# Which queue loads the key and query weights, and how the first third of the context is signalled

### What is the reference?

```python
def _L0_xattn_ref(x, content_embeddings, Wq, bq, Wk, bk, Wv, bv, Wo, bo):
    queries = x @ Wq.T + bq
    keys = content_embeddings @ Wk.T + bk
    values = content_embeddings @ Wv.T + bv
    scale = 1.0 / jnp.sqrt(jnp.asarray(C, x.dtype))
    attn = softmax(einsum('bqc,bkc->bqk', queries, keys) * scale)
    out = x + einsum('bqk,bkc->bqc', attn, values)
    return out @ Wo.T + bo
...
x = x + tanh(g_xattn[0]) * _L0_xattn_ref(layernorm(x), ctx_1024, ...)
x = x + tanh(g_ffn[0]) * _L0_ffn_ref(layernorm(x), Wg, bg, W1, W2)   # top 2 of 8 experts
```

### What was edited?

The loads of Wk and Wq move from SyncE's queue to ScalarE's, ahead of bq and bk there. The first four context tiles are still loaded by two transfers of two tiles, but each raises a semaphore of its own, so that the transposes of group 0 wait for the first of them alone and those of group 1 for the second.

```diff
-            for n in range(0, third, 2):
-                sp.dma_start(ctx_nat[:, n:n + 2, :], full[:, n:n + 2, :]).then_inc(ld["ctx0"], 16)
-            sp.dma_start(wk[:], Wk.rearrange("(a p) d -> p a d", p=P)).then_inc(ld["wkq"], 16)
-            sp.dma_start(wq[:, :, 0:D], Wq.rearrange("(a p) d -> p a d", p=P)).then_inc(ld["wkq"], 16)
+            sp.dma_start(ctx_nat[:, 0:2, :], full[:, 0:2, :]).then_inc(ld["ctx0"], 16)
+            sp.dma_start(ctx_nat[:, 2:third, :], full[:, 2:third, :]).then_inc(ld["ctx0b"], 16)
...
-                piece, count_of = ((("ctx0", 32),) * 2 + (("ctx1", 16),) * 2 + (("ctx2", 32),) * 3)[g]
+                piece, count_of = ((("ctx0", 16), ("ctx0b", 16)) + (("ctx1", 16),) * 2 + (("ctx2", 32),) * 3)[g]
...
+                act.dma_start(wk[:], Wk.rearrange("(a p) d -> p a d", p=P)).then_inc(ld["wkq"], 16)
+                act.dma_start(wq[:, :, 0:D], Wq.rearrange("(a p) d -> p a d", p=P)).then_inc(ld["wkq"], 16)
                 act.dma_start(wq[:, :, D], column(bq)).then_inc(ld["bq"], 16)
                 act.dma_start(bk_col[:], column(bk)).then_inc(ld["bk"], 16)
```

More of the change, by code:

```diff
@@ L176, in flamingo_layer @@
         B = bank("B")
-        ld = {n: sem("ld_" + n) for n in ("wkq", "bq", "bk", "ctx0", "ctx1", "ctx2", "wo", "wv", "bvo", "gates",
+        ld = {n: sem("ld_" + n) for n in ("wkq", "bq", "bk", "ctx0", "ctx0b", "ctx1", "ctx2", "wo", "wv", "bvo", "gates",
                                           "x0", "x1", "w1", "w2", "wg")}
```

### What does the profiler show before the change?

One profiled execution on the slowest core, in us unless ns is written; L12 is line 12 of the kernel. 1 busy time (PEld: TensorE's weight loads), 2 busy tenths in 40 slices (PEclk: granted clock), 3 DMA queues, 4 the chain that ended last, 5 costly groups with the idle time before them and its releaser, 6 DMA issues.

```text
span 281.3 us, 6413 instructions
## 1 busy us (share of the span) xinstructions
PE 275.7 (98%) x2061; PEld 269.9 (96%) x2061; DVE 185.9 (66%) x667; ACT 134.9 (48%) x304; POOL 51.9 (18%) x120
## 2 busy tenths in 40 slices
PE   6999999999999999999999999999999999999995
PEld 6998999999999999999999999999999999999994
DVE  0788587494584864946748558476475677777774
ACT  1666286344434534445335343453347565555540
POOL 1021076110101101101011010110050242222221
PEclk9999999999999999999999999999999999999999
DMA  7980000000000000000000000000000000000012
GB/s 197 370 265 3 0 2 1 2 1 3 0 0 2 0 0 0 0 0 0 0 0 0 0 0 0 0 1 0 0 0 2 0 3 37 37 37 37 37 38 77
DMA packets 7215, 8.14 MB, mean 29 GB/s; under 512 B 3670, under 2 KB 5536, under 8 KB 6944
## 3 DMA queue, kind: packets, MB, share of 16 engines
q1 hardware_dynamic: 6656, 7.95, 8.4%
q10 hardware_dynamic: 544, 0.00, 0.1%
HBM read 5.85 MB, written 2.10 MB: 28 GB/s over the span
## 4 chain that ended last, share of the span: by engine, by line
PE 97%; DMA 2%; issue 0%; DVE 0%; ACT 0%; SPq 0%
PE A L434 13%; PE A L436 13%; PE A L435 13%; PE S L434 12%; PE S L436 12%; PE S L435 12%; PE T L558 8%; PE T L703 2%; DMA ctx_nat<-in_ctx 2%; PE S L448 1%; PE B L682 1%; PE B L519 1%; PE T L464 1%; PE T L436 1%; PE T L435 1%; PE T L434 1%
## 5 line engine op out<-in xcount | busy, mean ns | idle before, releaser
L866 ACT ACTIVATE pT_hi<-T 128x512 fp32r<-128x512 f32 x64 | 33.1, 517 | 78.6 <-PE T L558 78.6
L434 PE MATMUL A<-VO_hi,pT_hi 128*128 128x256 f32 (+1 forms) x208 | 59.9, 288 | 0.0
L435 PE MATMUL A<-VO_lo,pT_hi 128*128 128x256 f32 (+1 forms) x208 | 58.5, 281 | 0.0
L436 PE MATMUL A<-VO_hi,pT_lo 128*128 128x256 f32 (+1 forms) x208 | 58.5, 281 | 0.0
L434 PE MATMUL S<-KQ_hi,xnT_hi 128*128 128x402 f32 (+1 forms) x128 | 47.9, 374 | 0.0
L436 PE MATMUL S<-KQ_hi,xnT_lo 128*128 128x402 f32 (+1 forms) x128 | 44.1, 345 | 0.0
L435 PE MATMUL S<-KQ_lo,xnT_hi 128*128 128x402 f32 (+1 forms) x128 | 44.0, 344 | 0.0
L1090 DVE TENSOR_TENSOR pT_lo<-T,pT_hi 128x512 fp32r<-128x512 f32 x64 | 37.2, 581 | 6.0 <-ACT pT_hi L866 5.0
L1074 DVE CUSTOM_DVE_ANT_0 probs<-S,key_bias 128x402 f32<-128x402 f32 x64 | 36.5, 570 | 4.2 <-PE S L436 3.0
L435 PEld LDWEIGHTS A<-VO_lo,pT_hi 128*128 128x128 f32 (+1 forms) x208 | 39.3, 189 | 0.0
L436 PEld LDWEIGHTS A<-VO_hi,pT_lo 128*128 128x128 f32 (+1 forms) x208 | 39.2, 189 | 0.0
(11 more groups left out here) (187 smaller groups left out, 597.0 us busy)
## 6 DMA issues: line engine op xcount, KB each, us to landing
X<-in_x SPq DMA_DIRECT2D x2, 1024.0 KB, 9.1
out<-X SPq DMA_DIRECT2D x7, 256.0 KB, 2.0
ctx_nat<-in_ctx SPq DMA_DIRECT2D x2, 512.0 KB, 5.9
ctx_nat<-in_ctx SPq DMA_DIRECT2D x2, 256.0 KB, 3.9
w<-in_L_ffn_W SPq DMA_DIRECT2D x1, 512.0 KB, 11.8
w<-in_L_ffn_W SPq DMA_DIRECT2D x2, 256.0 KB, 10.7
wk<-in_L_xattn_Wk SPq DMA_DIRECT2D x1, 256.0 KB, 4.8
wq<-in_L_xattn_Wq SPq DMA_DIRECT2D x1, 256.0 KB, 5.1
```

The lines of the kernel that those rows point to most:

```text
L434: pe.matmul(dst, lhs_hi, rhs_hi, start=first, stop=False)
L435: pe.matmul(dst, lhs_hi, rhs_lo, start=False, stop=False)
L436: return pe.matmul(dst, lhs_lo, rhs_hi, start=False, stop=last)
L866: act.activation(dst, src, ACT.Copy).then_inc(s_pT_hi, 1)
```

### How long did it take before?

| quantity | before |
|---|---|
| device time, median of three runs | 282.7 us (282.33, 282.7, 283.37) |
| span of the profiled execution, first to last instruction | 281.3 us |
| PE busy | 275.7 us, 98% of the span |
| DVE, ACT, POOL busy | 185.9, 134.9, 51.9 us |
| chain that ended last | PE 97%, DMA 2%, the rest 1% |
| mean granted clock of PE | 1.000 |

### What did the forecast say?

PE, busy 98% of the span, was taken as the bound. The earlier transposes' win, at best 1.42 us, turned into a wait before the product, summing to about 0.3 us loss: 283.0 us forecast, range 282.0 to 284.4.

### Did it help?

Slower: a run takes 1.4% more time than it did.

| quantity | before | after |
|---|---|---|
| device time, median | 282.99 us (4 runs, 282.33 to 283.37) | 286.74 us (4 runs, 286.22 to 287.39) |
| ratio, 95% interval | | 1.0136 (1.0117 to 1.0156) |
| device time and span of the profiled execution | not recorded, 281.3 us | 286.46 us, 284.7 us |
| PE busy | 275.7 us | 277.4 us |

The kernel is slower by 3.75 us in the median, and the ratio of the runs is 1.0136. The runs of either kernel lie up to 1.2 us apart, and the profile of the kernel before, with a span of 281.3 us, is one of its longer runs (near 283.2 us), so that the two profiles differ by 3.4 us and not by 3.75. TensorE's timeline of the changed kernel answers to the earlier trace rows; the columns are start us, duration us, engine, line, operation, tiles, count (x8 is eight instructions of one kind), and in brackets the idle time before and what ended it.

The account below looks back on a forecast made before the run.

Parts of the forecast that it names:

- The start of PE's work is passed on to the end one for one.: Whole kernel: PE hardly ever waits after its first transposes, so any shift of its first steps reaches the end unchanged.
- The split wait lets the transposes begin earlier but the product needs its weights and bq in any case.: Kernel start: group 0 needs only the first 256 KB, winning at best 1.42 us; the product still needs Wk, Wq, bq.
- Wq would land at 6.5 to 7.5 us.: Loads before the Wk-Wq product: DMA engines already full, a second queue adds no bandwidth, Wq expected at 6.5 to 7.5 us.
- bq would land 0.5 to 1.5 us behind Wq, so the product would start near 7.9 us.: Before the Wk-Wq product: bq, now queued behind both weights, lands 0.5 to 1.5 us after Wq; start 7.9 instead of 7.54.
- the term of the sum for this wait: Before the Wk-Wq product: the transposes' win turns into a wait there, a loss of about 0.3 us, 0.1%.
- The strongest way to a slower time: Initial loads: queues alternate by transfer, Wq and bq come at 9.5 us, about 284.6 us; slower by over 0.5%: 0.16.

### Why was the prediction wrong?

The main cause of the loss: the weights and bq on a second queue came to share the DMA engines with the second and third thirds of the context, whose packets (single contiguous pieces in the trace) are up to 4 KB against 1 KB for the weights and 4 bytes for bq, and bq, the last of the three loads that the product of Wk and Wq needs, landed only at 9.56 us. That product, on the path of everything behind it, started 2.15 us later, and PE (TensorE) ran at half pace for longer, 1.28 us more; with the move of the weights alone the kernel took 287.12 us, the same ratio to before, 1.0136, as with the whole change.

- *The start of PE's work is passed on to the end one for one.* Right: the first product of the context with the folded weights (KQ) came 3.43 us later and the span grew by 3.4.
- *The split wait lets the transposes begin earlier but the product needs its weights and bq in any case.* Right: the first group of transposes began at 4.57 us instead of 5.81, and PE then idled 2.73 us before the product. With the signal split and the weights left on SyncE's queue, the kernel took 282.3 us, not measurably different from before (ratio 0.9992, 0.9973 to 1.001).
- *Wq would land at 6.5 to 7.5 us.* Right: 6.52.
- *bq would land 0.5 to 1.5 us behind Wq, so the product would start near 7.9 us.* This step failed: the term of the sum for this wait was 0.3 us and measured 2.15. bq landed 3.04 us behind Wq and the product started at 9.69. The estimate took the 1.0 us between bk and bq before, when bq and bk ran beside the first context pieces in 2 KB packets. In the changed kernel bq's 256 packets ran beside 4 KB packets of context, and then beside later weights. With the context loaded in 2 KB packets, bq came 1.6 us behind Wq and the kernel took 284.74 us; with the later context and all loads behind it held back until bq had landed, bq came about 0.2 us behind and the kernel took 284.42 us. Nor was it bq's place in the queue: with bq issued first, bq landed at 4.4 us, Wq at 10.0, and the kernel took 287.76 us.
- *The strongest way to a slower time: the queues alternate transfer by transfer, SyncE's larger pieces crowd out the weights, Wq and bq come only at 9.5 us, giving 284.6 us.* This came close in its start, 9.69 us, but by another way: the weights were in by 6.52 us and bq alone was late, held up by packets and not by whole transfers. Its time was 2.1 us short of the 286.74 measured, and slower by over 0.5% had a chance of only 0.16.
- *A term was missing from the sum: PE's pace.* The sum put nothing for it; it cost 1.28 us, 0.96 of it in the product and 0.32 in the transposes behind it. PE starts one of the product's eight instructions every 0.43 us where the granted clock reads 0.50 (the 1.2 GHz level), and every 0.21 us at full pace (2.4 GHz). In the profile of the kernel before, PE went on from transposes to product without a gap and was at full pace for the last three of the eight; in the profile of the changed kernel it was not yet at full pace when it began to wait, idled 2.7 us, and took 3.56 us for the product, against 2.60 before. With nine unneeded products put into the wait, the product started at 9.90 us, no earlier, but ran at full pace, and the kernel took 284.48 us, 2.3 us less than the changed one.

The Trainium skill, in "DMA: Bandwidth & Descriptors", section "Queues, rings and completion order", says that each DMA engine goes round the queues it has work for and drains one whole packet, typically about 9 to 17 descriptors, before it switches. The trace agrees that the turns do not go by bytes: while the product waited, from 6.5 to 8.5 us, 208 packets of ScalarE's queue passed beside 195 of SyncE's, with next to no bytes beside 0.64 MB. What the trace counts as a packet is one contiguous piece, not the packet of several descriptors that the Trainium skill means; how many pieces pass in one turn no run here shows. The Trainium skill, in "TensorE: Matmul & The Clock Gate", section "What's actually happening", says of TensorE's clock that half rate is the default state and that activity lifts it; the granted clock of 0.50 after the idle stretch from 6.7 to 9.6 us, in the kernel with the weights alone moved, agrees.

Left open: whether the DMA engines alternate strictly one piece for one. The counts were 208 to 195 here, and with bq issued first 138 to 132 between 7.0 and 8.5 us, but no run separated a single DMA engine. How much of the 1.28 us of lost pace another pair of runs would show is open too, since the pace at the start differed from profile to profile.

### What carries over to other kernels?

In the kernel before, with all large loads on one queue, the weights were issued ahead of the later context and were in by 7.2 us: there the order of issue worked as a priority. A second queue gave that up, and a load of many small packets beside loads of few large ones was served by the packet (208 beside 195), not by the byte. Count the packets of what is needed first and the size of the packets beside it, not the bytes alone. Where a wait moves ahead of a TensorE step, price the pace after the wait (1.28 us here) as well as the wait itself (2.15 us).

### What did the runs show of the hardware that was not expected?

- One kilobyte in 256 packets of 4 bytes landed 3.04 us behind its predecessor beside context in 4 KB packets, 1.6 us beside context in 2 KB packets, and about 0.2 us with the later context and the loads behind it held back.
- The granted clock in the view by stretch reads 1.00 throughout the first 18 us of the kernel before and of the changed one, although instructions of the product came 0.43 us apart in both, the pace at which they came where the column reads 0.50 (the weights alone moved). At the start of these executions the pace of the instructions told more than the column.
- When PE first reached full pace differed from profile to profile: by 4.5 us in the one with the filled wait, ahead of that wait; at about 9.4 us in the kernel before, at about 13.9 us in the changed one.
